# One block from the opening to the whitening loop, three Newton steps instead of four, and another step table

## The diff under test

The opening is no block of its own any more: its five instruction lists, and those of the whitening loop, are called inside the stream's block, ordered by semaphores alone. In the opening the projections of theta, phi and g are plain float32 matmuls of the raw tiles (two of each kind for a tile, instead of six float32r ones over the split tiles), theta and phi of all tiles come first, and g is projected and pooled in between the chunks; `w_o` is split on POOL, and g on DVE. The x tiles 8 and 9 alone are split. The stream's tables move steps of the second half of an image, and the DMA queue takes stores, loads and row maxima at other steps. At the end POOL adds the four parts of `y_sum` and DVE the four of the last tile, so that two matmuls instead of sixteen make the column sums; ACT runs a square root ahead; three Newton steps are made instead of four and `SETTLED` is 1e-8; the first tile is transposed and split during the last steps; the fold's work follows at once; and the whitening loop runs before the branch. The branch now holds the elimination, the fold and a whole second whitening pass.

```diff
-NEWTON_STEPS = 4
-SETTLED = 1e-9
+NEWTON_STEPS = 3
+SETTLED = 1e-8
...
-    PROJ_STEPS = (1, 5, 11, 17, 21, 25, 33, 37)
-    MOMENT_STEPS = (15, 29, 43, 59)
+    PROJ_STEPS = (1, 5, 11, 17, 21, 25, 33, 39)
+    MOMENT_STEPS = (15, 31, 43, 59)
     TURN_STEP = 51
-    XHI_STEPS = (3, 11, 16, 19, 28, 32, 34, 42)
-    STACK_STEPS = (10, 13, 19, 21, 27, 28, 36, 40)
+    XHI_STEPS = (3, 11, 16, 19, 24, 31, 33, 44)
+    STACK_STEPS = (10, 15, 19, 21, 24, 30, 36, 42)
...
+            banks = [ps_scores[:, k // 2, (k % 2) * NT:(k % 2 + 1) * NT] for k in range(4)]
+            areas = [(ps_st, ps_oy)[k % 2][:, :, :].rearrange("p a n -> p (a n)") for k in range(LEAD - 1)]
+            areas.append(ps_scores[:, 1, :])
+            order = [("g", 0), ("chunk", 0), ("chunk", 1), ("g", 1), ("g", 2), ("chunk", 2), ("g", 3), ("chunk", 3),
+                     ("g", 4), ("chunk", 4), ("g", 5), ("chunk", 5), ("g", 6), ("g", 7), ("chunk", 6), ("turn", 0)]
+            order += [("chunk", k) for k in range(7, LEAD)]
+            EARLY = TILES - 2
...
+            def sync(sp):
+                def load_x(k):
+                    sp.dma_start(raw_of(k), xT[k // TILES, k % TILES]).then_inc(o_x[k], 16)
+
+                load_x(0)
+                sp.dma_start(w3[:, :, 3 * DA:P], w_phi.rearrange("(a p) d -> p a d", p=P)).then_inc(o_w, 16)
+                sp.dma_start(w3[:, :, 2 * DA:3 * DA], w_theta.rearrange("(a p) d -> p a d", p=P)).then_inc(o_w, 16)
+                for k in range(1, 3):
+                    load_x(k)
+                sp.dma_start(w_gs[:, :, :], w_g.rearrange("(a p) d -> p a d", p=P)).then_inc(o_wg, 16)
+                for k in range(3, TILES + 2):
+                    load_x(k)
...
+                for t in range(2):
+                    sp.wait_ge(o_max, NC * (t + 1))
+                    for j in range(NC):
+                        cols = slice(t * NT + j * P, t * NT + (j + 1) * P)
+                        sp.dma_start(theta[SHIFT:SHIFT + 1, 0, cols].bitcast(F32),
+                                     neg_max[:, t % TURNS, j:j + 1].bitcast(F32)).then_inc(o_row[t], 16)
...
+            def tensor(pe):
+                def theta_phi(k):
+                    if k >= 4:
+                        pe.wait_ge(o_thlo, k - 3)
+                        pe.wait_ge(o_phipool, k - 3)
+                    if k == 0:
+                        pe.wait_ge(o_w, 64)
+                    pe.wait_ge(o_x[k], 16)
+                    for cc in range(CC):
+                        last = pe.matmul(banks[k % 4], w3[:, cc, :], raw_of(k)[:, cc, :], start=(cc == 0),
+                                         stop=(cc == CC - 1))
+                    last.then_inc(o_tp, 1)
...
+                def project_g(k):
+                    if k == 0:
+                        pe.wait_ge(o_wg, 16)
+                    if k < 4:
+                        pe.wait_ge(o_thlo, k + 5)
+                        pe.wait_ge(o_phipool, k + 5)
+                    else:
+                        pe.wait_ge(o_gpool, k - 3)
+                    for cc in range(CC):
+                        last = pe.matmul(banks[k % 4], w_gs[:, cc, :], raw_of(k)[:, cc, :], start=(cc == 0),
+                                         stop=(cc == CC - 1))
+                    last.then_inc(o_g, 1)
...
+                def scores(k):
+
+                    if k == 0:
+                        pe.wait_ge(o_phi2, 2)
+                        pe.wait_ge(o_philo, 2)
+                    if k % NC == 0:
+                        pe.wait_ge(o_thlo, k // NC + 1)
+                    if k == LEAD - 1:
                         pe.wait_ge(o_gpool, TILES)
...
+                    elif k >= 2:
+                        pe.wait_ge(o_z, k - 1)
+                    for h in range(2):
+                        last = pe.matmul(areas[k][:, h * NT:(h + 1) * NT], theta[0:SHIFT, 0, k * P:(k + 1) * P],
+                                         phi[0:SHIFT, 0, h * NT:(h + 1) * NT], start=True, stop=True)
+                    last.then_inc(o_scores, 1)
+
+                def turn_g():
...
+                for k in range(TILES):
+                    theta_phi(k)
+                for kind, k in order:
+                    if kind == "g":
+                        project_g(k)
+                    elif kind == "chunk":
+                        scores(k)
+                    else:
+                        turn_g()
+
...
+                for k in range(TILES - 1):
+                    theta_hi(k)
+                phi_hi(0, EARLY)
+                theta_hi(TILES - 1)
+                phi_hi(EARLY, TILES - EARLY)
+                split_x(TILES)
+                split_x(TILES + 1)
+                for kind, k in order:
+                    if kind == "chunk":
                         exp_sum(k)
...
+                    elif kind == "turn":
+                        act.wait_ge(o_gT, 1)
+                        act.copy(g_val[:, 0, :, :].rearrange("p m d -> p (m d)"), ps_scores[:, 0, :]
+                                 ).then_inc(o_gval, 1)
...
+                for k in range(TILES - 1):
+                    pool_phi(k)
+                    theta_lo(k)
+                pool_phi(TILES - 1)
+                phi_lo(0, EARLY)
+                theta_lo(TILES - 1)
+                phi_lo(EARLY, TILES - EARLY)
+                for kind, k in order:
+                    if kind == "g":
+                        pool_g(k)
+                    elif kind == "chunk":
+                        maximum(k)
+                        if k == LEAD - 1:
+                            split_g()
...
+                    first.sync(sp)
+                    for k in range(2):
+                        sp.wait_ge(o_xhi, k + 1)
+                        sp.wait_ge(o_xlo, k + 1)
+                        load_xt(k + 2)
+                    sp.wait_ge(o_g, 5)
...
-                        if b == 6 and t + 2 < rows:
+                        if b == 7 and t + 2 < rows:
                             turn_max(t + 2)
-                        k = projected(q, XHI_STEPS, 2)
+                        k = projected(q, XHI_STEPS, 3)
                         if k is not None and k + 4 < loads:
                             load_xt(k + 4)
-                        k = projected(q, STACK_STEPS, 2)
+                        k = projected(q, STACK_STEPS, 1)
                         if k is not None:
                             third_theta(k)
                             second_phi(k)
-                        if b == 6 and t >= 1:
+                        if b == 5 and t >= 1:
                             store_y(t - 1)
...
+                        if q == 0:
+                            pe.wait_ge(o_z, LEAD - 1)
+                            pe.wait_ge(o_gval, 1)
+                            pe.wait_ge(o_glo, 1)
...
+                    first.tensor(pe)
+                    pe.wait_ge(o_shift, 2)
+                    pe.wait_ge(o_zero, 4)
+                    pe.wait_ge(o_xhi, 2)
+                    pe.wait_ge(o_xlo, 2)
+                    pe.wait_ge(o_whi, 2)
+                    pe.wait_ge(o_wlo, 2)
+                    pe.wait_ge(o_wo, 3)
+                    pe.wait_ge(o_z, LEAD - 2)
...
-                    pe.wait_ge(s_ysum, 16 * last)
-                    for j in range(NC):
-                        pe.matmul(ps_st[0:1, 0, 0:C], ones[:, 0:1], y_sum[:, j, :], start=(j == 0), stop=False)
-                    for j in range(NC):
-                        sums = pe.matmul(ps_st[0:1, 0, 0:C], ones[:, 0:1], y_val[:, last % 3, j, :], start=False,
-                                         stop=(j == NC - 1))
-                    sums.then_inc(f_sum, 1)
+                    pe.wait_ge(f_early, 2)
+                    pe.matmul(ps_st[0:1, 0, 0:C], ones[:, 0:1], y_sum[:, 0, :], start=True, stop=False)
+                    pe.wait_ge(f_late, 1)
+                    pe.matmul(ps_st[0:1, 0, 0:C], ones[:, 0:1], late_sum, start=False, stop=True).then_inc(f_sum, 1)
                     summary_tensor(pe, acc, room)
+                    white.tensor(pe)
 
...
+                    first.scalar(act)
+                    act.wait_ge(o_philo, 2)
+                    act.wait_ge(o_g, 2)
+                    act.wait_ge(o_z, LEAD)
...
+                    dve.tensor_reduce(late_sum, y_val[:, last % 3, :, :].rearrange("p j c -> p c j"), AX.X, ALU.add
+                                      ).then_inc(f_late, 1)
...
+                    pool.tensor_tensor(y_sum[:, 0:2, :], y_sum[:, 0:2, :], y_sum[:, 2:4, :], ALU.add).then_inc(f_early, 1)
+                    pool.wait_ge(f_early, 1)
+                    pool.tensor_tensor(y_sum[:, 0, :], y_sum[:, 0, :], y_sum[:, 1, :], ALU.add).then_inc(f_early, 1)
+                    white.gpsimd(pool)
...
+                    if half == 1 and i >= NEWTON_STEPS - 2:
+                        b = i - NEWTON_STEPS + 2
+                        pe.wait_ge(landed[0], 16)
+                        for j in range(NC):
```

(176 more changed lines are left out.)

517 lines of the change are left out of this document (177 added, 340 removed).

## The program it belongs to

```python
B, H, W, C = 16, 64, 64, 256            # Ca = 32, Cg = 128, all float32
# layer 0: attention over 4096 positions against 1024 pooled ones, per image
theta = x @ w_theta                      # [B, 4096, 32]
phi = maxpool2x2(x @ w_phi)              # [B, 1024, 32]
g = maxpool2x2(x @ w_g)                  # [B, 1024, 128]
attn = softmax(theta @ phi.T)
y = sigma * ((attn @ g) @ w_out) + x
# layer 1: whitening over all 65536 positions
m = y.mean(positions); f = y - m
ff = (1 - 1e-3) * (f @ f.T) / (n - 1) + 1e-3 * I     # 256 x 256
L = cholesky(ff); out = (inv(L) @ f) * gamma + beta
```

## Where the time went without the edit

| quantity | value |
|---|---|
| median of 3 runs (lowest, highest) | 2549.21 us (2546.58, 2549.56) |
| the profiled execution's own time, and its span | 2551.26 us, 2549.3 us |
| PE busy (matmul) | 2466.4 us, 97% |
| DVE, ACT, POOL busy | 77%, 73%, 58% |
| granted TensorE clock, mean | 0.988 |
| DMA in the whitening stage (slices 35 to 39 of 40) | 338 to 357 GB/s, busy share 9 tenths |
| chunk scores L698 in the stream, PE idle before them | 37.8 us, 30.0 of it behind ACT L860 |
| transposed scores L735, PE idle before them | 8.3 us |
| row maximum of a chunk on DVE, L986 x503 | mean 1219 ns |

### Profiler output for the unedited kernel

The page is one execution under the profiler, slowest core; times in us unless marked ns, Lnnn a source line. Parts: engine busy times, 40 slices in busy tenths (PEclk is TensorE's granted clock), DMA queues, the critical chain, the costliest instruction groups (busy, mean ns, idle before and its releaser), DMA issues. The chain is left out here.

```text
span 2549.3 us, 37122 instructions
## 1 busy us (share of the span) xinstructions
PE 2466.4 (97%) x11016; PEld 1841.0 (72%) x11016; DVE 1964.5 (77%) x2608; ACT 1849.5 (73%) x3222; POOL 1470.4 (58%) x1163
## 2 busy tenths in 40 slices
PE   6999999999999999999999999999999998999998
PEld 4676767676767777777767777777777766888887
DVE  7778788888888887878787878787878764666665
ACT  5777778787778787877777777878787770555555
POOL 5566767676767666666666767666666660111111
PEclk8999999999999999999999999999999999999999
DMA  2455555555455555555554555545554544999995
GB/s 99 120 137 139 137 139 137 135 140 130 134 130 142 130 137 129 146 127 148 124 147 124 140 135 134 140 134 130 145 124 119 123 115 168 338 355 356 357 355 207
DMA packets 197695, 414.72 MB, mean 163 GB/s; under 512 B 91152, under 2 KB 95376, under 8 KB 197520
## 3 DMA queue, kind: packets, MB, share of 16 engines
q1 hardware_dynamic: 160800, 278.94, 35.4%
q0 software_dynamic: 36720, 133.71, 21.6%
HBM read 201.66 MB, written 134.22 MB: 132 GB/s over the span
## 5 line engine op out<-in xcount | busy, mean ns | idle before, releaser
L860 ACT ACTIVATE dump<-ps_scores,neg_max 128x1024 bf16<-128x1024 f32 x503 | 560.9, 1115 | 267.5 <-DVE neg_max L986 267.0
L868 ACT ACTIVATE e_val<-ps_st 128x512 f32<-128x512 f32 x1024 | 598.6, 598 | 177.7 <-PE ps_st L735 173.3
L986 DVE TENSOR_REDUCE neg_max<-ps_scores 128x1 fp32r<-128x1024 f32 x503 | 613.0, 1219 | 97.3 <-PE ps_scores L698 94.8
L1130 POOL TENSOR_TENSOR e_lo<-e_val,e_hi 128x512 fp32r<-128x512 f32 x384 | 518.6, 1351 | 289.6 <-ACT e_hi L877 269.1
L764 PE MATMUL ps_oy<-e_val,g_val 128*128 128x512 f32 x1024 | 531.4, 600 | 0.0
L735 PE MATMUL ps_st<-theta,phi 97*128 97x512 f32 x1024 | 494.9, 484 | 8.3 <-PEq L237 5.7
L1142 POOL TENSOR_TENSOR y_split<-y_val,y_split 128x1024 fp32r<-128x1024 f32 x127 | 305.1, 2402 | 207.8 <-DVE y_split L1041 203.9
L698 PE MATMUL ps_scores<-phi,theta 96*128 96x512 f32 x1006 | 363.2, 442 | 37.8 <-ACT dump L860 30.0
L1112 POOL TENSOR_TENSOR x_lo<-x_raw,x_hi 128x1024 fp32r<-128x1024 f32 x118 | 282.0, 2395 | 39.0 <-ACT x_hi L829 38.4
L698 PEld LDWEIGHTS ps_scores<-phi,theta 96*128 96x128 f32 x1006 | 185.8, 190 | 155.2 <-issue 80.9
L735 PEld LDWEIGHTS ps_st<-theta,phi 97*128 97x128 f32 x1024 | 194.7, 190 | 138.8 <-ACT e_val L868 61.4
(11 more groups left out here) (234 smaller groups left out, 4978.0 us busy)
## 6 DMA issues: line engine op xcount, KB each, us to landing
x_nat<-in_xN SPq DMA_DIRECT2D x128, 512.0 KB, 7.1
y_sum<-y_val POOLq DMA_DIRECT2D x127, 512.0 KB, 5.7
y_spill<-y_val SPq DMA_DIRECT2D x127, 512.0 KB, 5.9
x_raw<-in_xT SPq DMA_DIRECT2D x122, 512.0 KB, 4.0
theta<-y_spill SPq DMA_DIRECT2D x64, 512.0 KB, 6.3
y_split<-y_spill SPq DMA_DIRECT2D x64, 512.0 KB, 6.4
out<-y_val POOLq DMA_DIRECT2D x64, 512.0 KB, 6.1
out<-x_nat POOLq DMA_DIRECT2D x64, 512.0 KB, 6.1
```

Of the source, the lines that this page charges most:

```text
L860: act.activation(dump[:, k % 2, :], half_of("chunk", k), ACT.Exp, bias=neg_max[:, t % TURNS, j:j + 1].bitcast(F32), accum_out=total[:, t % ...
L868: act.activation(e_val[:, q % RING, :], ps_st[:, q % 2, :], ACT.Exp).then_inc(s_e, 1)
L986: dve.tensor_reduce(neg_max[:, t % TURNS, j:j + 1], half_of("chunk", k), AX.X, ALU.max, negate=True).then_inc(s_max, 1)
L1130: pool.tensor_tensor(e_lo[:, splits(q) % SPLIT_RING, :], e_val[:, q % RING, :], e_hi[:, splits(q) % SPLIT_RING, :].bitcast(F32), ALU.subtr ...
```

## On the chip

The kernel needs nearly the same time, 0.24% less.

The changed kernel takes 2544.41 us (median of 20 runs) against 2549.06 us before (20 runs): ratio 0.9976, 95% interval 0.9968 to 0.9984. It is faster, by 4.7 us, and not by the 36 us of the forecast. The profiled execution has a span of 2542.5 us, 6.8 us less than before.

A forecast was written before the change was run, and what follows sets the result against it. PE was taken as nearly always busy in the stream and alone in whitening's chain of waits; 21 + 2 + 5 + 9 - 3 + 2 = 36 us saved gives 2513 us. The range's limits are not given.

The forecast's parts named there:

- the opening: Before the stream's first exponential: x tiles' arrival leads, first exponential near 39.5 instead of 61.2 us, saving about 21 us.
- the summary behind the stream: Between stream and first whitening product: 2 us from column sums, 5 from Newton steps, 9 from the stretch behind them.
- the step table: In the stream: can only win part of PE's 38 us idle ahead of the chunks; put down as 2 us.
- the whitening loop: Last part of the kernel: its chain of waits is PE alone, so it does not get much shorter; no term.
- The column sums and the Newton steps: Behind the stream: sixteen sum matmuls become two, saving 2 us; two of eight Newton steps go, saving 5 us.
- the block ends, the branch and the separate fold: Between Newton steps and first whitening product: without these, about 6 of 15 us stay, 9 us saved.
- The branch behind the loop: Behind the whitening loop, at the kernel's end: gives back some 3 us.
- The elimination and the second whitening pass: In the end branch: run if three Newton steps leave a row's squared error above 1e-8; time then beyond 2900 us.

## Looking back

### Why the forecast of 36 us was wrong, and why the change wins 5 us

The forecast: 21 us won in the opening, 16 us in the summary behind the stream, 2 us by the step table, 3 us lost at the end, and nothing changed in the whitening loop. The main cause of the miss: the new step table lengthens the stream by 13.15 us (2063.88 us from its first exponential to the last tile's output, 2050.73 before), which takes back nearly all of the 14.7 us that the new opening wins. With the stream's whole schedule put back and the rest of the change kept, the kernel took 2529.84 us (ratio 0.9922) and its stream 2050.58 us. Most of the loss is one number: with the second entry of `STACK_STEPS` back at 13 instead of 15 the kernel took 2533.87 us and its stream 9.4 us less.

- The opening: forecast 21 us, measured 14.7 us (first exponential at 46.55 instead of 61.21 us). The step that failed is what limits it: PE's matmuls had no term. The forecast had the x tiles' arrival lead, the chunks start near 21 us, DVE's sum of 16.5 us behind, and then 2 us without a name up to the first exponential (1.6 us in the trace). In fact the x tiles have all landed by 18 us and PE leads: a tile's theta and phi in plain float32 matmuls take 1.7 us, the first two tiles 5.8 us together, the eight end at 22 us, and the first maximum starts at 25.87 us, 4.9 us late. Then g's matmuls, plain as well, make DVE wait before six of its eight poolings, 3.4 us in all, so that its part takes 19 us. The price was to be had from the trace before: in the stream four of eight blocks have a plain product of e and g (L764), 512 matmuls, which the page gives as 1024 records with 531.4 us busy, so one matmul is two records and about 1 us busy.
- The column sums and the Newton steps: forecast 2 and 5 us, and 9 us for the block ends, the branch and the separate fold that went away, 16 us in all. Measured 14.86 us from the last tile's output to the first whitening product. The size held, and the traces show the mechanism: the sums take 1.4 instead of 3.6 us, and a Newton step keeps its 2.56 to 2.6 us in the first half. In the second half two steps took 3.38 and 2.87 us at a lower granted clock (0.66 from 2136 to 2141 us), which nothing in the forecast allowed for. No run takes these parts one by one.
- The whitening loop was taken to stay as it was. It is 4.4 us longer, all of it in front of the second product: from the first product to the second it is 7.33 us, in the steady state 2.95 us. Some 3.1 us are there because tile 1 is transposed and split only behind the first product, and 1.3 us because the first product itself runs at a lower granted clock (0.67 from 2149 to 2154 us). A part of the summary's gain is lost at the first turn of the next loop. The forecast left this term out.
- The branch behind the loop: forecast 3 us, measured 5.2 us. Without it the kernel took 2539.56 us, and from the last whitening matmul to the end it was 6.84 us instead of 11.97 us.
- The step table: forecast 2 us won, with the argument that it can only win part of the 38 us that PE idles ahead of the chunks. This is the step that failed most: 13.15 us lost, 15 us off. The idle time in a row of the profile is a bound on what can be won and none on what can be lost. The table moved the theta and phi residues of one tile on DVE (0.68 and 0.28 us) ahead of a row maximum. Behind this maximum stand ScalarE's exponential and high part and POOL's low part; all came later against PE, and four steps on two DVE operations met POOL's at a worse moment and ended 0.6 us later, the second held until POOL's x_lo was done. This path is read from the timelines; that the place of the two operations is what counts is shown by a run (next). PE, which waited 2.0 us once in each image for the exponential of the chunk two before, then waited 2.6 us, in each of the thirteen images looked at. With the same table, but these two operations behind the maximum instead of ahead of it, the kernel took 2530.87 us and the wait was 2.0 us. In the kernel before, with the one entry changed to 15 and nothing else, the wait grew to 2.6 us too, and the kernel took 2562.04 us (ratio 1.0049, 1.003 to 1.0068).
- The elimination and the second whitening pass, which would have made the kernel slower by 380 us and more, are not run: the span ends 10 us behind the last store's issue.

The terms of the profiled executions add up: -14.66 + 13.15 - 14.86 + 4.40 + 5.17 = -6.8 us. Against the forecast the step table misses by 15.2 us, the opening by 6.3, the whitening loop by 4.4, the branch by 2.2 and the summary by 1.1, which together are the 29.2 us between 36 and 6.8. The medians of 20 runs of each kernel give -4.7 us.

The wait of the transposed scores for the row of maxima (7.5 us over thirteen images, 1.8 before) looked like the second cause and was none that could be taken away by itself: with the DMA queue's steps put back it fell to 1.7 us, and the kernel took 2545.91 us. In the kernel with the two operations behind the maximum it was 10.9 us, and the kernel took 2530.87 us. What is left of the stream's loss, 3.7 us with the one entry put back, has not been traced to an entry; two executions of one stream differ by some 2 us.

### What to carry to other kernels

When the engine that sets the time runs nearly back to back, a table that moves small work on the other engines is not free: read, for each entry that moves, what stands behind it in that engine's own order and who waits for that. A wait in the profile that has grown is a suspect and no verdict; here one of the two new ones could be taken away without any gain, and the other, 0.6 us in each image, went away with the cause. Time won at the front of a long steady loop must be looked for at its end too: two marks, one at each side of each stage, show which stage gave it back.

### What the runs showed of the hardware

DVE's phi operation (32 x 128, both inputs in SBUF) takes 0.28 us alone and 2.38 us when it starts at 1661.61 us beside POOL's x_lo (1661.00 to 1663.84 us): it ends at 1663.99 us, 0.15 us behind POOL's. In the kernel with DVE's theta and phi operations moved behind the row maximum it is the same, 2.50 us beside an x_lo of 2.39 us. This agrees with the Trainium skill, page "SBUF — State Buffer", section "Who interferes with whom": a VectorE instruction with two SBUF inputs contends with a GpSimd instruction that reads SBUF, the shared port pair is an exclusive lock, and the order of issue decides which of the two is held.

The granted clock can fall in the summary, and then costs as much as the change won. Of the kernel before (busy time of each engine in a stretch, us and instructions, then granted clock, DMA share, GB/s):

```profile
2142.00:2152.00 10.00, 9.79 (x68) 8.22 (x67) 4.58 (x18) 0.00 (x0) 0.00 (x0) 1.00 0.00 1
```

Of the kernel before with the one entry at 15, the same part of the summary:

```profile
2126.00:2146.00 20.00, 19.24 (x137) 16.73 (x137) 9.52 (x38) 2.05 (x4) 0.00 (x0) 1.00 0.86 344
2146.00:2161.00 15.00, 14.79 (x68) 14.50 (x68) 5.01 (x18) 0.00 (x0) 0.00 (x0) 0.50 0.00 1
```

The same stretch of 68 matmul records takes 15 us at a granted clock of 0.50, which is the 1.2 GHz level, and 10 us at 1.00, the 2.4 GHz level. PE had been busy for 19.24 of the 20 us before it fell, and for the same 19.24 of 20 us in the kernel before, where the clock stayed at 1.00. Why it fell in this execution and not in the other is open. The changed kernel has such stretches too, 0.66 from 2136 to 2141 us and 0.67 from 2149 to 2154 us.
